# The end of the expert stage: an odd table closed early, later adds into the output in turn, and a new split of the merge

**Profiler page.** How to read it: one execution, slowest core, us unless ns; L and a number is a source line. 1 busy time by engine, 2 the same in 40 slices (tenths; PEclk the granted TensorE clock), 3 DMA queues, 4 the chain that set the end, 5 groups by cost and what they waited for, 6 DMA issues and landing times.

```text
span 995.4 us, 13117 instructions
## 1 busy us (share of the span) xinstructions
PE 927.2 (93%) x4130; PEld 459.4 (46%) x4130; DVE 630.7 (63%) x1124; ACT 409.8 (41%) x896; POOL 605.1 (61%) x550
## 2 busy tenths in 40 slices
PE   5998999969999998999999999989999999999993
PEld 4454555423444433455454454335555555555530
DVE  5896978468988988788888878942222222222222
ACT  5664666424555534666666653321111111111100
POOL 4787787249999996887777740133455445544430
PEclk9999999999999999999999999999999999999996
DMA  8556342193343333500104049379999999999658
GB/s 285 155 192 227 116 139 95 49 168 54 57 73 58 54 53 91 212 22 23 26 28 138 1 162 327 111 242 347 337 346 347 337 340 334 336 330 335 136 87 214
DMA packets 105250, 173.75 MB, mean 175 GB/s; under 512 B 49712, under 2 KB 49856, under 8 KB 104800
## 3 DMA queue, kind: packets, MB, share of 16 engines
q1 hardware_dynamic: 88512, 129.13, 40.3%
q0 software_dynamic: 16672, 43.79, 18.1%
HBM read 130.72 MB, written 35.48 MB: 167 GB/s over the span
## 4 chain that ended last, share of the span: by engine, by line
PE 51%; POOL 14%; DVE 6%; issue 5%; DMA 2%; ACT 1%; DVEq 0%; POOLq 0%; ACTq 0%
PE PS L1680 17%; PE PS L1697 9%; PE PS L1492 6%; PE PS L1521 6%; PE PS L1508 5%; POOL ARENA L727 5%; POOL ARENA L720 4%; PE PS L1659 2%; PE PS L380 2%; DMA SLAB<-odd_sum 1%; DVE ARENA L1282 1%; DVE CT L1281 1%; POOL ARENA L715 1%; POOL ARENA L707 1%; PE PS L1455 1%
## 5 line engine op out<-in xcount | busy, mean ns | idle before, releaser
L779 POOL TENSOR_TENSOR ARENA<-ARENA 128x512 f32<-128x512 f32 x128 | 130.5, 1042 | 43.2 <-DVE ARENA L1094 43.2
L1455 PE MATMUL PS<-SLAB,ARENA 128*128 128x512 bf16 x512 | 116.5, 383 | 10.8 <-DVE ARENA L1021 8.2
L1968 ACT ACTIVATE ARENA<-PS 96x192 f32<-96x192 f32 x64 | 20.9, 326 | 243.2 <-PE PS L1680 243.2
L818 POOL DMA_INDIRECT out<-ARENA,idx x32 | 45.9, 1435 | 120.4 <-DVE ARENA L1314 120.4
L1875 ACT ACTIVATE ARENA<-PS,ARENA 128x512 f32<-128x512 f32 x128 | 86.5, 684 | 39.2 <-DVE ARENA L1088 39.2
L1680 PE MATMUL PS<-SLAB,ARENA 128*96 128x384 f32 x240 | 94.8, 496 | 0.0
L1302 DVE SCALAR_TENSOR_TENSOR ARENA<-PS,ARENA 96x192 f32<-96x192 f32 x64 | 26.4, 413 | 99.8 <-ACT ARENA L1968 99.8
L1455 PEld LDWEIGHTS PS<-SLAB,ARENA 128*128 128x128 bf16 x512 | 49.5, 98 | 75.2 <-issue 19.1
L1314 DVE COPY ARENA<-PS 96x512 f32<-96x512 f32 x64 | 41.1, 682 | 67.1 <-PE PS L1697 62.9
L1088 DVE TENSOR_REDUCE ARENA<-PS 128x2 f32<-128x1024 f32 x64 | 75.5, 1219 | 10.0 <-PE PS L1492 9.7
L811 POOL DMA_INDIRECT ARENA<-rows,idx x64 | 59.8, 934 | 35.1 <-DVE idx L1295 11.2
(11 more groups left out here) (282 smaller groups left out, 1832.8 us busy)
## 6 DMA issues: line engine op xcount, KB each, us to landing
SLAB<-in_L_ffn_w_gate SPq DMA_DIRECT2D x30, 384.0 KB, 19.7
SLAB<-in_L_ffn_w_up SPq DMA_DIRECT2D x30, 384.0 KB, 20.4
X<-in_L_ffn_w_down SPq DMA_DIRECT2D x14, 768.0 KB, 18.7
SLAB<-in_L_ffn_w_down SPq DMA_DIRECT2D x10, 768.0 KB, 18.1
CT<-in_L_ffn_w_gate SPq DMA_DIRECT2D x16, 384.0 KB, 20.1
CT<-in_L_ffn_w_up SPq DMA_DIRECT2D x16, 384.0 KB, 20.8
X<-in_ctx SPq DMA_DIRECT2D x4, 1024.0 KB, 8.9
XNT<-in_L_ffn_w_gate SPq DMA_DIRECT2D x16, 256.0 KB, 2.7
```

The source lines that it names most:

```text
L779: last = pool.tensor_tensor(prob[s % 4][:, h, :], prob[s % 4][:, h, :], rec[:, s % 4, h:h + 1].to_broadcast([P, D]), ALU.mult)
L1455: last = pe.matmul(bank(b), QT[:, par, k * P:(k + 1) * P], w[:, k, c * D:(c + 1) * D], start=(k == 0), stop=(k == KD - 1))
```

**Starting point.**

| | us |
|---|---|
| time, median of 3 (lowest, highest) | 991.05 (990.61, 991.67) |
| span of the profiled execution | 995.4 |
| TensorE busy | 927.2 (93%) |
| VectorE busy | 630.7 (63%) |
| GpSimd busy | 605.1 (61%) |
| ScalarE busy | 409.8 (41%) |
| hardware DMA queue, share of 16 engines | 40.3%, 129.13 MB |
| software DMA queue (GpSimd), share of 16 engines | 18.1%, 43.79 MB |

**Reference program.**

```python
x = x + tanh(g_ffn[1]) * moe(layernorm(x))          # x: 2048 x 512

def moe(x):
    topk_w, topk_ids = grouped_topk(x @ gate_w, bias)          # 6 of 64
    buf = tokens of each expert, at most CAP = 96 rows         # 64 x 96 x 512
    h = silu(buf @ w_gate) * (buf @ w_up)                      # 64 x 96 x 192
    out = h @ w_down                                           # 64 x 96 x 512
    y = segment_sum(out * weight, token, 2048)                 # scatter add
    return y + (silu(x @ ws_gate) * (x @ ws_up)) @ ws_down
```

**Patch.** The odd table takes the odd experts of the first 28 pairs only (`CLOSED` = 32 - 4) and is then read into SBUF whole, 12 tiles as `odd_low` and 4 as `odd_l`. The odd experts of the last four pairs add into `out`. From expert 57 on each add waits until the add before it has landed, as both go to one table. At the end the first six tiles of `odd_low` go from SBUF into `out` by a DMA that accumulates; six more tiles (two pieces of three) and the last four are read from `out`, added by VectorE and stored.

```diff
--- before.py
+++ after.py
@@ -474,15 +474,20 @@
             sem(n) for n in ("row_turned", "bt_out", "gu6_done", "sil6_ready", "h6_ready", "h6_turned", "ht6_out", "y6_done",
                              "o_ready", "merged"))
         odd_in, shared_stored = sem("odd_in"), sem("shared_stored")
-        even_in, EVEN0 = g_in, 48
+        CLOSED = PAIRS - 4
+        MERGED, PIECE = 6, 3
+        (even_in, EVEN0), (odd_low_in, ODD_LOW0), (odd_high_in, ODD_HIGH0) = (g_in, 48), (spare_stored, 64), (sw_in, 80)
+        piece_in = [(c_in[0], 16), (yg_in[0], 16)]
 
         used[0] = 0
         xg = arena(GR * RW).rearrange("p (r d) -> p r d", r=GR)
         assert used[0] <= ROUTE
         used[0] = 0
         ssil_l, ub_l, hs_l = arena(SW), arena(D // 2), arena(SW)
-        odd_l = SLAB[:, 0:KD * D].rearrange("p (n d) -> p n d", n=KD)
-        even_l = SLAB[:, KD * D:2 * KD * D].rearrange("p (n d) -> p n d", n=KD)
+        odd_l = ct_flat[:, 0:KD * D].rearrange("p (n d) -> p n d", n=KD)
+        even_l = x_flat[:, (NT - KD) * D:NT * D].rearrange("p (n d) -> p n d", n=KD)
+        odd_low = xnt_flat[:, 0:NS * D].rearrange("p (n d) -> p n d", n=NS)
+        even_low = ct_flat[:, KD * D:(KD + NS - MERGED) * D].rearrange("p (n d) -> p n d", n=NS - MERGED)
         assert used[0] <= ROUTE
         used[0] = ROUTE
         bT = arena(2 * KD * CAP).rearrange("p (r k c) -> p r k c", r=2, k=KD)
@@ -597,14 +602,24 @@
                 sp.wait_ge(g_in6[GR - 1], 16)
                 for t in range(5, PAIRS):
                     load_pair(sp, t, gu6_done, y6_done)
-                sp.wait_ge(gu6_done, 2 * (PAIRS // PW * PW) + 2)
-                sp.wait_ge(y6_done, PAIRS // PW * PW + 1)
+                sp.wait_ge(gu6_done, 2 * CLOSED)
+                sp.wait_ge(y6_done, CLOSED)
+                sp.wait_ge(added[1], 16 * CLOSED)
+                sp.dma_start(odd_low[:, 0:MERGED, :], odd_v[:, 0:MERGED, :]).then_inc(odd_low_in, 16)
+                sp.dma_start(odd_low[:, MERGED:NS, :], odd_v[:, MERGED:NS, :]).then_inc(odd_high_in, 16)
+                sp.dma_start(odd_l, odd_v[:, NS:NT, :]).then_inc(odd_in, 16)
                 sp.wait_ge(added[0], 16 * PAIRS)
-                sp.dma_start(even_l, out[NS * P:T, :].rearrange("(n p) d -> p n d", p=P)).then_inc(even_in, 16)
                 sp.wait_ge(added[1], 16 * PAIRS)
-                sp.dma_start(odd_l, odd_sum[NS * P:T, :].rearrange("(n p) d -> p n d", p=P)).then_inc(odd_in, 16)
+                sp.dma_start(even_l, out_v[:, NS:NT, :]).then_inc(even_in, 16)
+                for n in range(2):
+                    sp.dma_start(even_low[:, PIECE * n:PIECE * (n + 1), :],
+                                 out_v[:, MERGED + PIECE * n:MERGED + PIECE * (n + 1), :]).then_inc(piece_in[n][0], 16)
+                for n in range(2):
+                    tiles = slice(MERGED + PIECE * n, MERGED + PIECE * (n + 1))
+                    sp.wait_ge(sh_ready, NS + n + 1)
+                    sp.dma_start(out_v[:, tiles, :], odd_low[:, tiles, :]).then_inc(shared_stored, 16)
                 for n in range(KD):
-                    sp.wait_ge(sh_ready, NS + n + 1)
+                    sp.wait_ge(sh_ready, NS + n + 3)
                     sp.dma_start(out_v[:, NS + n, :], odd_l[:, n, :]).then_inc(shared_stored, 16)
 
             @block.gpsimd
@@ -814,8 +829,10 @@
                 def add(e):
 
                     need(pool, added[e % 2], e // 2 * 16)
+                    if e >= 2 * CLOSED + 1:
+                        pool.wait_ge(added[1 - e % 2], (e + 1) // 2 * 16)
                     pool.wait_ge(o_ready, e + 1)
-                    pool.indirect_dma_start((out, odd_sum)[e % 2], bass.IndirectOffsetOnAxis(ap=idx[0:CAP, e:e + 1], axis=0),
+                    pool.indirect_dma_start(odd_sum if e % 2 and e < 2 * CLOSED else out, bass.IndirectOffsetOnAxis(ap=idx[0:CAP, e:e + 1], axis=0),
                                             ob[0:CAP, e % OR, :], None, compute_op=ALU.add).then_inc(added[e % 2], 16)
 
                 pool.wait_ge(idx_ready, 1)
@@ -835,9 +852,10 @@
                         gather(e + GR + 2)
                 for n in range(2):
                     pool.wait_ge(added[n], 16 * PAIRS)
-                pool.dma_start(out[0:NS * P, :], odd_sum[0:NS * P, :], accum_op=ALU.add, max_dma_last_dim=4 * 4 * D).then_inc(merged, 16)
+                pool.wait_ge(odd_low_in, ODD_LOW0 + 16)
+                pool.dma_start(out_v[:, 0:MERGED, :], odd_low[:, 0:MERGED, :], accum_op=ALU.add).then_inc(merged, 16)
                 pool.wait_ge(merged, 16)
-                pool.wait_ge(shared_stored, 16 * KD)
+                pool.wait_ge(shared_stored, 16 * (2 + KD))
 
             @block.vector
             def _(dve):
@@ -1335,6 +1353,12 @@
                 dve.wait_ge(even_in, EVEN0 + 16)
                 dve.wait_ge(odd_in, 16)
                 own.link(dve.tensor_tensor(odd_l, odd_l, even_l, ALU.add))
+                dve.wait_ge(odd_high_in, ODD_HIGH0 + 16)
+                for n in range(2):
+                    tiles = slice(MERGED + PIECE * n, MERGED + PIECE * (n + 1))
+                    dve.wait_ge(piece_in[n][0], piece_in[n][1] + 16)
+                    dve.tensor_tensor(odd_low[:, tiles, :], odd_low[:, tiles, :], even_low[:, PIECE * n:PIECE * (n + 1), :],
+                                      ALU.add).then_inc(sh_ready, 1)
                 for n in range(KD):
                     dve.wait_ge(sd_done, NS + n + 1)
                     dve.scalar_tensor_tensor(out=odd_l[:, n, :], in0=bank((2, 3, 4, 5)[n]), scalar=tgate[:, 3:4], in1=odd_l[:, n, :],
```

**Forecast.** The prediction took the last pair of expert adds, then the 16 DMA engines, to set the end. Adds 7 us later, traffic 2 us longer and about 1 us more gave +10 us: 1001 us, range 995 to 1008.

**Effect.** New time over old: 1.0169, so slower.

The changed kernel takes 1009.97 us (median of 4, 1007.97 to 1011.29) against 991.01 us (median of 4, 990.61 to 991.67). The ratio estimated from the single runs is 1.0169, 95% interval 1.0136 to 1.0202, so 16.8 us slower (13 to 20); the two medians lie 19.0 us apart. The forecast was 1001 us with a range of 995 to 1008. The direction was right; the size, 10 us, was too small, and the median lies 2 us above the range.

What follows compares the result with a forecast made beforehand.

Steps and rivals of the forecast that it cites:

- The last add first, the DMA engines then, set the end: End of the kernel: the last pair of expert adds, then the 16 DMA engines, set the end; TensorE ends early.
- Adds in turn at 4.3 us each put the last landing 7 us later: Last expert adds: 59 to 63 wait for each other at 4.3 us, landing about 974.3 instead of 967.4.
- The early read falls where DMA is a third busy and costs perhaps 1 us: Odd-table read of 4.2 MB at about 936 to 949 us: perhaps 1 us for add 56 or 57.
- The traffic behind the last add grows from 24 to about 26 us: After the last add: reads and stores 16 us plus accumulation 7.5 to 13; total 23.5 to 29, likeliest 26, before 24.
- the rate of the small adds: Accumulation at the end: 1.57 MB at about 120 GB/s, as estimated for ten adds of 2 KB rows, takes 13 us.
- Sum, 7 + 2 + about 1 = 10: Whole kernel: 7 us from adds in turn, 2 from traffic behind the last add, about 1 more, +10 us.

**Why the direction was right and the size too small.**

The main cause of the 16.8 us (13 to 20) is that the late adds go into one table and so must wait for each other's landing. With the change's new traffic and its early read kept, but the late odd adds in a table of their own and without those waits (a table that nothing reads, so the output lacks their share), the kernel took 994.11 us beside 993.13 for the kernel before, ratio 1.0006: no loss was left that could be measured. With the waits alone put into the kernel before, it took 1005.03 beside 993.13, ratio 1.0110, so 10.9 us more. The rest comes from the 4.2 MB read of the odd table, and only through those waits. The changed kernel without that read took 1004.51 beside 993.13, ratio 1.0096, so with the waits the read costs about 7 us by the ratios (1.0169 against 1.0096, each with 0.3% to either side) and 4.4 by the traces; without the waits it costs nothing measurable. Losses in microseconds are by these ratios, which are estimated from the single runs, and so differ somewhat from the distances of the medians.

Point by point, as the prediction went:

- *The last add first, the DMA engines then, set the end.* Right. In the chains of waits of both kernels the last add is followed by a read, and VectorE waits for it; from the last landing the end came 28.0 us later before and 28.2 us after.
- *Adds in turn at 4.3 us each put the last landing 7 us later.* This is the first step that failed, as a size. 4.3 us is the time from an add's issue to its landing, as the overlapping adds of the kernel before show it. An add that waits for that landing does not issue at once: in the changed kernel an add lands 4.06 us after its issue, and the next one issues 0.9 us after that, so the pace is 4.93 us. The 0.9 could have been read before. In the kernel before, GpSimd needs as much from the end of VectorE's copy to its add. The chain of waits of the kernel before (start, us, what):

```profile
959.69 0.70 DVE ARENA L1314
960.39 0.03 issue
...
961.35 1.40 POOL out L818
```

  The prediction let the adds fall behind only from expert 59 on. At 4.93 us two adds in turn, 9.9 us, are already longer than the 9.1 us between two pairs, so they fall behind from 57 on, and seven steps from expert 56 end 10.3 us later than before, not 7. The trace with the waits but without the early read showed 10.8, and its time was 9.5 us longer.
- *The early read falls where DMA is a third busy and costs perhaps 1 us.* The second step that failed, by about as much: 4.4 us by the traces. A third busy is the share without the read; the read itself fills the engines (0.99 and 1.06 busy from 935 to 945 us), and just then the adds of experts 56 and 57 are under way. They landed after 7.3 and 5.9 us, and the steps behind them became 8.0 and 6.7 us instead of 4.9 each. In the kernel before, such a delay is absorbed: with a read of the same size put there two adds landed after 6.8 and 7.3 us, the next pair waited for VectorE all the same, and the kernel took 995.25 us beside 993.13, ratio 1.0012 (0.9979 to 1.0045). The chain of adds in turn has no slack and hands on nearly all: 4.9 us longer in its steps, 4.4 at the last landing.
- *The traffic behind the last add grows from 24 to about 26 us.* This term failed the other way, too high by 2 us. Engine time was 24.0 us after and 24.1 before: the accumulating DMA of 1.57 MB took 8.8 us (179 GB/s), where the rate of the small adds had given 13, and reads and stores 15.2 us, not 16. VectorE's sums and the stores behind them added nothing that shows: the stretch behind the last landing grew by 0.2 us in all.
- *Sum, 7 + 2 + about 1 = 10.* The prediction does not say whether the last 1 is for the early read or for VectorE's sums. In the terms that the traces show: 10.8 for the turns, 4.4 for the read under them, 0.2 for the traffic, 15.4. The 2 us too many for the traffic hid part of what the turns and the read lacked; that the forecast came as near as it did is in part luck.

What the loss is not: a matter of how many adds wait. With only the last three adds in turn in the kernel before, it took 1002.68 us beside 991.74, ratio 1.0096 or 9.5 us more, against 10.9 for seven. VectorE's copies in the kernel before show how far apart the pairs come:

```profile
937.65 1.28 DVE L1314 COPY ARENA<-PS 96x512 f32<-96x512 f32 x2 [2.08 <-PE PS L1697]
...
946.78 1.28 DVE L1314 COPY ARENA<-PS 96x512 f32<-96x512 f32 x2 [2.07 <-PE PS L1697]
...
955.12 1.28 DVE L1314 COPY ARENA<-PS 96x512 f32<-96x512 f32 x2 [1.99 <-PE PS L1697]
...
959.69 1.28 DVE L1314 COPY ARENA<-PS 96x512 f32<-96x512 f32 x2 [2.92 <-PE PS L1697]
```

Two adds in turn take 9.9 us. Against gaps of 9.1 and 8.3 us that loses 0.8 and 1.5 us. The last gap is 4.6 us, and there most of the loss arises. By this count, closing the table two pairs later would save some 2 us of the turns; no run closed it later.

Why adds into one table must be in turn at all is told by the Trainium skill, in DMA: Bandwidth & Descriptors, section "Rules for kernel authors": an accumulating DMA reads its destination and writes it later, and another write of the same bytes in between is lost. No run here overlaps two adds into one table. The same page, in "Anatomy of one DMA — SWDGE (gpsimd) path", puts a DMA at about 2.0 us plus its bytes over 436 GB/s; for the 196,608 bytes of an add that is an estimate of 2.45 us. In the trace it is 4.06 us from issue to landing, and only the part behind GpSimd's own 1.40 us, 2.66 us, is near the estimate. By that estimate some 0.45 us of the 4.93 us of a turn are bytes. That fits the 39 GB/s of the stretch but not its busy share: 0.32 of 4.93 us are 1.6 us of all 16 engines for each add, so rows of 2 KB that accumulate keep the engines busy for longer than the estimate has it.

One thing stays open: the ratios put the full change at 16.8 us and the traces at 15.4. So does how the loss divides: 9.5 us for the turns and about 7 for the read under them by the ratios, 10.8 and 4.4 by the traces. The intervals hold both, and no run was made to part them.

**What to carry to other kernels.**

Before two streams of accumulating DMAs are joined into one, count the pace of one waiting for the other (issue, landing, and the issuing engine's start behind the semaphore), not the issue-to-landing time. Hold it against the shortest interval at which work arrives, here that of the last two pairs. Keep a second destination as long as adds still arrive: in this kernel the merge at the end cost no more than the new split, and the adds in turn cost 10 us. A bulk read cost nothing measurable beside adds with slack, and nearly its full delay beside a chain of adds without it.

**What the runs showed of the hardware.**

GpSimd took about 0.9 us from a landing to the start of the next indirect DMA that waited for it (4.95 us from issue to issue in the changed kernel, of which the add before takes 4.1 to land), as long as behind a VectorE copy. The pace of adds in turn undisturbed by a bulk read, 4.8 to 5.1 us, was the same in four kernels, into one table or alternating between two. An accumulating DMA from SBUF in rows of 2 KB used 8.8 us of 16 engines for 1.57 MB, 179 GB/s; that from one DRAM table into another used 15.2 us for 3.15 MB, 207 GB/s; reads and stores beside them ran at 345 to 351 GB/s, all in busy time of the engines. The accumulation in rows of 2 KB was thus 14% slower than that in larger packets, but the two also differ in their source, and no run parts these. An add beside which a 1 MB read started landed after 6.0 us instead of 4.1 to 4.3, in two kernels; the first two adds under the 4.2 MB read took 5.9 to 7.9 us, in three kernels.
